# Maximum matmuls of two heads on two row tiles of the array, one VectorE maximum over both banks

### Which function is being tuned?

```python
Q = x @ Wq + bq;  K = x @ Wk + bk;  V = x @ Wv + bv      # x [8, 4096, 1024]
Q, K = _rope_pair(Q, K)                                   # 16 heads of 64
scores = einsum('bhqd,bhkd->bhqk', Q, K)
scores = where(causal, -inf, scores)
attn = softmax(scores / sqrt(64))
x = _layernorm(x + (attn @ V).reshape(...) @ Wo + bo)
x = _layernorm(x + ffn(x))        # 8 experts, top 2, the rows that fit its batch
```

### What does the change do?

An S1 unit now stands for an even and an odd head. The odd heads' keys and queries move to partitions 64 to 127 (their maximum row to partition 0, the constant half below them), so that the S1 matmuls read only 64 partitions each: the even head the lower half of the array, the odd head the upper half, into two neighbouring AUX banks. One reduction reads both banks. A unit takes two neighbouring free banks, and a unit of any other kind takes a bank only where it leaves a free neighbouring pair. The two loads of a key or query chunk carry two heads each in place of one, queries go to DRAM in one store, and the maximum rows take two DMAs in place of one. The scores and context matmuls keep all 128 rows.

```diff
     def s1_main(self, s):
         j = qchunk(s)
-        return [Unit("S1", s, h, qt, c) for h in range(4) for qt in range(4) for c in range(j + 1)]
+        return [Unit("S1", s, h, qt, c) for h in range(2) for qt in range(4) for c in range(j + 1)]
...
         def take(x, k):
-            x.bank = min([b for b in range(5) if held[b] is None], key=lambda b: (freed[b], b))
-            x.slot0, x.prev = k, last[x.bank]
-            held[x.bank] = last[x.bank] = x
+            wide = 2 if x.kind == "S1" else 1
+            at = [b for b in range(6 - wide) if all(held[b + i] is None for i in range(wide))]
+            if wide == 1:
+                at = [b for b in at if any(held[y] is None and held[y + 1] is None and b not in (y, y + 1)
+                                           for y in range(4))]
+            x.bank = min(at, key=lambda b: (max(freed[b:b + wide]), b))
+            x.slot0, x.prev = k, last[x.bank:x.bank + wide]
+            for b in range(x.bank, x.bank + wide):
+                held[b] = last[b] = x
...
-    q_d = dram("q_d", [36, 4, 65, 512], BF16)
+    q_d = dram("q_d", [36, 128, 1024], BF16)
...
-    AUX = [es.enter_context(nc.psum_tensor(f"AUX{i}", [128, 512], F32)) for i in range(5)]
+    AUXB = es.enter_context(nc.psum_tensor("AUXB", [128, 5 * 512], F32))
+    AUX = [AUXB[:, 512 * i:512 * (i + 1)] for i in range(5)]
...
     def pe_maxima(e, x):
...
-        i = e.matmul(aux[:, 0:cols], qp[:, qbuf(s), h, 128 * qt:128 * (qt + 1)], kp[:, n % NSLOT, h, 0:cols],
-                     start=True, stop=not masked)
-        if masked and s < 4:
-            i = e.matmul(aux[:, :], IDENT[:, :], MASKS[:, 512 * (c - 2 * qt):512 * (c - 2 * qt + 1)],
-                         start=False, stop=True)
-        elif masked:
-            i = e.matmul(aux[:, cols - 128:cols], IDENT[:, :], MASKD[:, :], start=False, stop=True)
+        for r in range(2):
+            i = e.matmul(AUX[x.bank + r][:, 0:cols],
+                         qp[64 * r:64 * (r + 1), qbuf(s), 2 * h + r, 128 * qt:128 * (qt + 1)],
+                         kp[64 * r:64 * (r + 1), n % NSLOT, 2 * h + r, 0:cols], start=True, stop=not masked)
+        for r in range(2):
+            if masked and s < 4:
+                i = e.matmul(AUX[x.bank + r][:, :], IDENT[:, :], MASKS[:, 512 * (c - 2 * qt):512 * (c - 2 * qt + 1)],
+                             start=False, stop=True)
+            elif masked:
+                i = e.matmul(AUX[x.bank + r][:, cols - 128:cols], IDENT[:, :], MASKD[:, :], start=False, stop=True)
         i.then_inc(s_u, 1)
...
-        e.tensor_reduce(mx[:, m, h, qt, c:c + 1], AUX[x.bank][:, 0:s1_cols(x)], axis=AX.X, op=ALU.max).then_inc(s_mx, 1)
+        both = AUXB[:, 512 * x.bank:512 * (x.bank + 2)].rearrange("p (r c) -> p r c", r=2)[:, :, 0:s1_cols(x)]
+        e.tensor_reduce(mx[:, m, 2 * h:2 * h + 2, qt, c], both, axis=AX.X, op=ALU.max).then_inc(s_mx, 1)
...
-            for pr in range(2):
-                for hh in range(2):
-                    e.dma_start(kp[0:64, n % NSLOT, 2 * pr + hh, :],
-                                st[64 * hh:64 * (hh + 1), 512 * pr:512 * (pr + 1)]).then_inc(s_kp[n % NSLOT], 16)
+            for r in range(2):
+                e.dma_start(kp[64 * r:64 * (r + 1), n % NSLOT, r:4:2, :],
+                            st[64 * r:64 * (r + 1), :].rearrange("p (h c) -> p h c", h=2)).then_inc(s_kp[n % NSLOT], 16)
...
-                    e.dma_start(qp[64:65, qbuf(x.a), 2 * x.b:2 * x.b + 2, :],
-                                MT[x.i % 2][:, :]).then_inc(s_mq[x.i % 2], 16)
+                    for r in range(2):
+                        row = 64 * (1 - r)
+                        e.dma_start(qp[row:row + 1, qbuf(x.a), 2 * x.b + r:2 * x.b + r + 1, :],
+                                    MT[x.i % 2][4 * r:4 * r + 4, :]).then_inc(s_mq[x.i % 2], 16)
```

More of the change, by code:

```diff
@@ L73, in s1_side @@
     def s1_side(self, s):
-        return [Unit("S1", s, h, qt, c) for c in range(4) for h in range(4) for qt in range(c // 2, 2)]
+        return [Unit("S1", s, h, qt, c) for c in range(4) for h in range(2) for qt in range(c // 2, 2)]
     def s1_main(self, s):
         j = qchunk(s)
-        return [Unit("S1", s, h, qt, c) for h in range(4) for qt in range(4) for c in range(j + 1)]
+        return [Unit("S1", s, h, qt, c) for h in range(2) for qt in range(4) for c in range(j + 1)]
     def s1_chunk(self, s, c):
-        return [Unit("S1", s, h, qt, c) for h in range(4) for qt in range(4)]
+        return [Unit("S1", s, h, qt, c) for h in range(2) for qt in range(4)]
     def build(self):
@@ L152, in block @@
             if nxt is not None:
-                last = max([i for i in range(n) for x, _, _ in at[i] if x.kind == "S1" and x.a == nxt and x.b < 2] + [0])
+                last = max([i for i in range(n) for x, _, _ in at[i] if (x.kind, x.a, x.b) == ("S1", nxt, 0)] + [0])
                 assert last < n - 5
@@ L198, in build @@
         for p in (1, 0):
-            lights[8 * p + 10 if p == 0 else 16:8 * p + 10 if p == 0 else 16] = [Unit("M", 4, p)]
+            lights[5 if p == 0 else 8:5 if p == 0 else 8] = [Unit("M", 4, p)]
         mixed(self.proj(24), lights, 0.04, 0.92)
@@ L265, in number @@
                 if p == n - 1:
-                    held[x.bank], freed[x.bank] = None, turn
+                    for b in range(x.bank, x.bank + (2 if x.kind == "S1" else 1)):
+                        held[b], freed[b] = None, turn
                     x.u, x.slot = len(self.units), k
@@ L332, in q_loads @@
 def q_loads(s):
-    return sum((4 + (x == 3)) if x < 4 else 1 for x in range(s + 1) if qbuf(x) == qbuf(s))
+    return 2 * sum(1 for x in range(s + 1) if qbuf(x) == qbuf(s))
 def mbuf(s):
@@ L352 @@
     "tab": ([4, 8, 128, 1536], BF16), "tabq": ([4, 128, 768], BF16),
-    "masks": ([128, 1024], BF16), "zrow": ([144, 512], BF16),
+    "masks": ([128, 1024], BF16),
 }
@@ L450, in build_program @@
     s_c, s_mk, s_bo = sem("consts"), sem("masks_side"), sem("bo_ld")
-    s_zr = sem("zero_rows")
     s_xc = [sem(f"xstore{i}") for i in range(8)]
@@ L512, in pe_bank, with pe_bank_of @@
     def pe_bank(e, x):
-        y = x.prev
+        for y in dict.fromkeys(x.prev):
+            pe_bank_of(e, y)
+    def pe_bank_of(e, y):
         if y is None:
@@ L554, in pe_maxima @@
         s, h, qt, c = x.a, x.b, x.c, x.d
-        aux = AUX[x.bank]
         n = od.kchunk(s, c)
@@ L569, in pe_turn @@
         s, h = x.a, x.b
-        e.wait_ge(s_m, max(od.max_count[(s, 2 * h)], od.max_count[(s, 2 * h + 1)]))
+        e.wait_ge(s_m, od.max_count[(s, h)])
         e.wait_ge(s_zero, 1)
@@ L613, in pe_unit @@
                     e.wait_ge(s_kneg[n // 4], 1)
-                e.wait_ge(s_kp[n % NSLOT], 64 * (n // NSLOT + 1))
+                e.wait_ge(s_kp[n % NSLOT], 32 * (n // NSLOT + 1))
             if x.i == 0:
@@ L698, in pe_scores @@
                 y = od.find[("M", s, h // 2, 0, 0)]
-                e.wait_ge(s_mq[y.i % 2], 16 * (y.i // 2 + 1))
+                e.wait_ge(s_mq[y.i % 2], 32 * (y.i // 2 + 1))
             assert n in keys_in
@@ L794, in dve_max @@
         m = mbuf(s)
-        e.tensor_reduce(mx[:, m, h, qt, c:c + 1], AUX[x.bank][:, 0:s1_cols(x)], axis=AX.X, op=ALU.max).then_inc(s_mx, 1)
+        both = AUXB[:, 512 * x.bank:512 * (x.bank + 2)].rearrange("p (r c) -> p r c", r=2)[:, :, 0:s1_cols(x)]
+        e.tensor_reduce(mx[:, m, 2 * h:2 * h + 2, qt, c], both, axis=AX.X, op=ALU.max).then_inc(s_mx, 1)
         if od.maxdone[(s, h)] is x:
             e.wait_ge(s_mx, x.i + 1)
-            y = od.find[("M", s, h // 2, 0, 0)]
+            y = od.find[("M", s, h, 0, 0)]
             if y.i >= 4:
@@ L803, in dve_max @@
                 e.wait_ge(s_zero, 1)
-            rows = mz[:, y.i % 4, 4 * (h % 2):4 * (h % 2) + 4]
+            rows = mz[:, y.i % 4, 0:8].rearrange("p (r u) -> p r u", r=2)
             if s < 4:
                 for u in range(2):
-                    i = e.tensor_reduce(rows[:, u:u + 1], mx[:, m, h, u, 0:2 * u + 2], axis=AX.X, op=ALU.max)
+                    i = e.tensor_reduce(rows[:, :, u], mx[:, m, 2 * h:2 * h + 2, u, 0:2 * u + 2], axis=AX.X, op=ALU.max)
             else:
-                i = e.tensor_reduce(rows, mx[:, m, h, :, 0:qchunk(s) + 1], axis=AX.X, op=ALU.max)
+                i = e.tensor_reduce(rows, mx[:, m, 2 * h:2 * h + 2, :, 0:qchunk(s) + 1], axis=AX.X, op=ALU.max)
             i.then_inc(s_m, 1)
@@ L827, in rotate @@
             if y.kind == "K":
-                e.wait_ge(s_kp[y.a % NSLOT], 64 * (y.a // NSLOT + 1))
+                e.wait_ge(s_kp[y.a % NSLOT], 32 * (y.a // NSLOT + 1))
             elif y.kind == "Q2":
@@ L831, in rotate @@
             else:
-                e.wait_ge(s_qst[sname(y.a) % 4], 64 * (sname(y.a) // 4))
+                e.wait_ge(s_qst[sname(y.a) % 4], 16 * (sname(y.a) // 4))
         if r > 0:
@@ L980, in dve_bias_rows, with kp_neg @@
         e.tensor_tensor(a, AUX[x.bank][:, :], a, ALU.add).then_inc(s_dm, 1)
-    def vector_program(e):
```

(35 more changed lines are left out.)

### What does the profiler show before the change?

How to read it: one execution, slowest core, us unless ns; L and a number is a source line. 1 busy time by engine, 2 the same in 40 slices (tenths; PEclk the granted TensorE clock), 3 DMA queues, 4 the chain that set the end, 5 groups by cost and what they waited for, 6 DMA issues and landing times.

```text
span 2564.8 us, 54185 instructions; the slowest of 8 cores (2544.5 to 2564.8 us)
## 1 busy us (share of the span) xinstructions
PE 2346.9 (92%) x13936; PEld 1259.6 (49%) x13936; DVE 1902.9 (74%) x3324; ACT 1721.1 (67%) x3457; POOL 823.2 (32%) x621
## 2 busy tenths in 40 slices
PE   4899888999999989999999999999999899998875
PEld 2566544455555554555555555555554444444432
DVE  3453476788887767888888777888877888877765
ACT  1345425777777767777777677777776887777764
POOL 2447773223243253132232531421423000111122
PEclk9999999999999999999999999999999999999997
DMA  9436775223323343323333333233323011222335
GB/s 163 109 78 144 172 176 136 52 63 71 70 56 80 98 105 65 84 47 69 79 69 87 94 77 81 42 76 70 79 59 68 21 42 44 83 73 84 109 107 175
DMA packets 101640, 221.78 MB, mean 86 GB/s; under 512 B 13372, under 2 KB 62552, under 8 KB 97256
## 3 DMA queue, kind: packets, MB, share of 16 engines
q0 software_dynamic: 22032, 80.23, 18.9%
q1 hardware_dynamic: 79320, 138.09, 16.7%
HBM read 241.71 MB, written 43.66 MB: 111 GB/s over the span
## 4 chain that ended last, share of the span: by engine, by line
PE 75%; DMA 7%; DVE 6%; issue 5%; ACT 3%; POOL 2%; SPq 0%; DVEq 0%; ACTq 0%; POOLq 0%
PE AUX L742 16%; PE AUX L559 16%; PE S L715 16%; PE AUX L673 8%; PE AUX L651 5%; PE AUX L656 4%; PE AUX L680 4%; DVE MX L795 3%; PE AUX L661 2%; ACT P L1101 2%; DMA XT<-ctx_d 1%; DMA XT<-x0T 1%; DMA KP<-ST 1%; PE S L718 1%; PE AUX L565 1%
## 5 line engine op out<-in xcount | busy, mean ns | idle before, releaser
L795 DVE TENSOR_REDUCE MX<-AUX 128x1 bf16<-128x512 f32 (+3 forms) x2400 | 1464.8, 646 | 357.5 <-PE AUX L559 233.6
L1101 ACT ACTIVATE P<-S 128x512 bf16<-128x512 f32 (+3 forms) x2304 | 1213.7, 558 | 297.8 <-PE S L715 168.2
L742 PE MATMUL AUX<-P,VP 128*128 128x512 bf16 (+3 forms) x2304 | 839.2, 364 | 70.3 <-ACT P L1101 66.9
L559 PE MATMUL AUX<-KP,QP 128*128 128x512 bf16 (+3 forms) x2400 | 851.1, 365 | 30.2 <-DVE MX L795 18.8
L715 PE MATMUL S<-QP,KP 128*128 128x512 bf16 (+3 forms) x2304 | 830.6, 365 | 20.8 <-DMA QP<-MT 20.8
L559 PEld LDWEIGHTS AUX<-KP,QP 128*128 128x128 bf16 x2400 | 233.7, 98 | 288.4 <-issue 89.3
L742 PEld LDWEIGHTS AUX<-P,VP 128*128 128x128 bf16 x2304 | 226.3, 98 | 286.3 <-issue 146.6
L715 PEld LDWEIGHTS S<-QP,KP 128*128 128x128 bf16 x2304 | 226.5, 98 | 179.2 <-issue 28.1
L838 POOL TENSOR_TENSOR ST<-EO,TAB 128x1024 bf16<-128x1024 bf16 x76 | 161.2, 2122 | 330.8 <-ACT EO L1051 308.9
L1051 ACT ACTIVATE EO<-AUX,CF 128x512 bf16<-128x512 f32 (+1 forms) x168 | 113.6, 677 | 184.9 <-PE AUX L673 177.1
L673 PE MATMUL AUX<-XT,WK 128*128 128x512 bf16 x640 | 184.0, 392 | 32.1 <-DMA XT<-x0T 26.5
(11 more groups left out here) (127 smaller groups left out, 2159.9 us busy)
## 6 DMA issues: line engine op xcount, KB each, us to landing
FW<-gu POOLq DMA_DIRECT2D x64, 512.0 KB, 5.5
XT<-xbf_d SPq DMA_DIRECT2D x24, 1024.0 KB, 5.1
TAB<-tab SPq DMA_DIRECT2D x48, 384.0 KB, 5.6
FW<-dn POOLq DMA_DIRECT2D x32, 512.0 KB, 5.3
KP<-ST SPq DMA_DIRECT2D x192, 64.0 KB, 4.6
XN<-x SPq DMA_DIRECT2D x20, 512.0 KB, 4.5
out<-XN SPq DMA_DIRECT2D x20, 512.0 KB, 2.9
QP<-q_d SPq DMA_DIRECT2D x32, 260.0 KB
```

The source lines that it names most:

```text
L559: i = e.matmul(aux[:, 0:cols], qp[:, qbuf(s), h, 128 * qt:128 * (qt + 1)], kp[:, n % NSLOT, h, 0:cols], start=True, stop=not masked)
L742: e.matmul(CTX[:, c0:nq], vp[:, n % NSLOT, kt % 4, VO[h]:VO[h] + 128], P[t % 3][:, c0:nq], start=first, stop=last).then_inc(s_pv, 1)
L795: e.tensor_reduce(mx[:, m, h, qt, c:c + 1], AUX[x.bank][:, 0:s1_cols(x)], axis=AX.X, op=ALU.max).then_inc(s_mx, 1)
L1101: e.activation(P[t % 3][:, c0:nq], S2[sbank(t)][:, c0:nq], AF.Exp, scale=0.125).then_inc(s_exp, 1)
```

### How fast was the old version?

| what | value |
|---|---|
| time, median of 3 | 2560.82 us (2556.27 to 2562.23) |
| profiled execution, its own time | 2566.35 us |
| span of the profiled execution, slowest core | 2564.8 us (cores 2544.5 to 2564.8) |
| granted TensorE clock, by core | 0.977 to 0.980 |
| busy: TensorE (PE) | 2346.9 us, 92% |
| busy: VectorE (DVE) | 1902.9 us, 74% |
| busy: ScalarE (ACT) | 1721.1 us, 67% |
| busy: GpSimd (POOL) | 823.2 us, 32% |
| chain that ended last | PE 75%, DMA 7%, DVE 6%, issue 5%, ACT 3%, POOL 2% |

### Did it help?

The edit cost 8.3% of the run time.

The changed kernel is slower: ratio 1.0834 to the kernel before, 95% interval 1.0791 to 1.0877, which on 2560.8 us is about 214 us more. Its median is 2785.77 us (2768.07 to 2835.9); the profiled execution took 2768.07 us.

The account below looks back on a forecast made before the run. The prediction took TensorE, busy 92% of the span, to bound the kernel. It summed 2561 + 10 (S1 pairs) - 30 (VectorE) + 48 (bank waits) to about 2590 us and predicted 2585 us, range 2440 to 2710.

Parts of the forecast that it names:

- the term for the banks: S1 pairs needing two neighbouring banks of about three free: a tenth of 1200 pairs wait 0.4 us, +48 us.
- The cost of the change of shape: TensorE entering and leaving the 64-row shape around S1 pairs: 0.1 us per change, 0.2 us a pair.
- the saved streaming is spent on it: S1 pairs on TensorE: about 0.445 us each against 0.43, over 1200 pairs 0 to +20 us.
- The credit for VectorE: Merged reductions on VectorE: 180 us less busy time, mostly off the path, so 30 us credited.
- The strongest other way: bf16 shape changes on TensorE cost half: 120 us saved, about 2470 us; faster by over 0.2% was given 0.40.

### Why was the prediction wrong?

It forecast slower, 2585 us in 2440 to 2710; the change costs 8.3%, about 214 us, and the time lies above the range.

**The cause of the slowdown is the wait for banks.** A pair of maximum matmuls needs two neighbouring banks, and with a context and a projection each holding one of five, one such pair of banks is left. 1063 of 1200 pairs take a bank whose last user is the pair just before, where in the kernel before only 6 of 2400 units did. So TensorE waits until VectorE has reduced both banks, 1.23 us, and then VectorE waits for TensorE. TensorE's gaps ahead of these matmuls that end with VectorE, or whose end the tail hides, went from 36 to 302 us. Three runs show that this is the loss. With the reduction cut to half of the columns and all else as changed, the kernel took 2562.53 us, ratio 0.9987: all of the loss is gone, while the gaps between the other matmuls stayed (161 us against 155), so that it isn't VectorE's other work that gained. With single units, full height and single reductions as before, but each unit in the second most recently freed bank, the kernel before rose by 7.1%. And with a sixth bank, so that a second pair of banks is there, the changed kernel fell from about 2833 us (the changed kernel with the scores issued one step ahead in place of two, which frees that bank) to about 2720, with its reductions untouched. That needed a bank order that spares the other units: with a first order, which packed context and projections into one pair of banks, the waits ahead of the maximum matmuls fell from 287 to 62 us as well, but the others waited in their place, and the time stayed at 2829.67 us.

**The step that failed is the term for the banks.** The prediction saw that about three banks are free and that a pair often waits for the pair before, and took "a tenth of the 1200 pairs wait 0.4 us", 48 us. Measured: about 300 of the pairs wait in plain sight, 0.74 us on the mean counted from the end of streaming (220 us), and some 350 more wait less than the 0.165 us tail and show no releaser, together 302 us against 36, so +266 us. About 63 of that replace the 0.1 us on entering the 64-row shape that the sum had already charged to each of these pairs, for it falls into the wait. That leaves about 203 us where the prediction had 48. The rate was guessed, although it could be read from the slots: nearly every pair follows its predecessor into the same banks, and most come two slots later. The term was short by a factor of four. With 203 in its place and nothing for VectorE, the prediction's own sum comes to 2774 us; the undisturbed executions took 2768 to 2786.

**The cost of the change of shape was right.** 0.1 us in and 0.1 us out, read from one 8-row fp32 matmul, was forecast for bf16 tiles of 64 rows. In the run with the half reduction, the gaps without a wait sum to 102 us ahead of 1043 pairs and 111 us behind 1140 (core 7), 0.1 us each. The Trainium skill's page "TensorEngine Tiling (Array Packing)" says under "Key Properties" that changing the tiling mode drains the engine; the traces agree, and the price here is those 0.1 us each way. With maximum matmuls of 64 rows, one at a time, in the kernel before, 0.32 us from the scores' start to theirs in place of 0.215, the kernel took 2934.16 us against 2565.91.

**That the saved streaming is spent on it was right where nothing waits.** Both tiles take 0.39 us together, one alone 0.38. A pair took 0.42 us between its neighbours, against 0.43 at full height (the prediction had 0.445 against 0.43), and with the half reduction, row tiles were worth only 5 to 7 us in time (2562.5 against 2567.55 and 2569.91 us). But in the real kernel they are worth more than the prediction gave: with full-height matmuls put back, everything else as changed, the time rose from 1.083 to 1.118, about 90 us. A shorter pair starts its reduction sooner, and a pair that waits pays only for leaving its shape: the matmul started 0.146 us after the end of the reduction whether it had 64 rows or 128. So a waiting pair gains about 0.1 us; over the 650 or so that wait that is about 65 us (an estimate), and the rest of the 90 stays open.

**The credit for VectorE didn't come.** 30 us were booked for merged reductions. Its busy time did fall, from 1464.8 to 1369.9 us for the maxima (95 us, not 180: the reductions of before overlap when they follow one another, two in 1.34 us where one takes 0.69). No gain in time is seen from it: VectorE's share of the chain rose from 6% to 21%, as the reductions came onto the path. Whether the merge itself cost or gave anything isn't shown, for no run reduced the two banks of a pair one after the other; two reductions in a row would free the second bank after 1.34 us in place of 1.23.

**The strongest other way didn't come.** It supposed cheap changes of shape; they cost what the 8-row matmul showed. The range was too narrow above, because the term with the least ground under it, the rate of waits, was given no spread of its own.

The same page of the Trainium skill warns under "Gotcha 1: PSUM Pressure" that row tiling increases the pressure on PSUM. The runs agree: not the bytes are short, but banks in rotation, and of the three runs that change only that rotation one moved the time by +7.1%, one by about -110 us, and the third, which passed the shortage on to the other units, hardly at all.

What stays open, besides the merge: how much of the loss a bank order alone would take back with the scores two steps ahead, which has no sixth bank to give; that wasn't tried.

### What carries over to other kernels?

A unit that takes twice the banks halves the rotation. Before pricing what a wider unit saves, count for each unit who used its bank last and how many slots ago: if it is the unit just before, producer and consumer take turns, and the consumer's whole operation stands on the path, here with VectorE busy 65% of the span. A faster producer is then worth more, about 90 us here, while where the banks came free in time row tiles alternating with full-height matmuls only broke even, at 0.2 us of shape changes per 0.215 us of streaming saved.

### What did the runs show of the hardware?

- Two 64-row matmuls of 512 columns on two row tiles, into two banks, took 0.39 us together, one alone 0.38 to 0.39.
- Entering and leaving the 64-row shape took about 0.1 us each in the median, the same as for the 8-row fp32 matmul of the kernel before.
- A matmul that waited for a reduction started 0.146 us after the reduction's end, with 64 rows (kernel after) as with 128 (kernel before, and the run at full height): the change into the 64-row shape fell into the wait.
- One reduction of 1024 fp32 columns over two banks took 1.23 us, two of 512 in a row 1.34, one 0.69.
- A wait of up to about 0.165 us ahead of a matmul shows no idle time and no releaser, since the modelled tail of the matmul ahead covers it: 82 us of gaps ahead of S1 matmuls in the kernel after, against 6 before. Only start-to-start distances show it.
